# Gates on un-normalised transposed rows with on-chip centred weights; a reordered drain, in a vision-transformer kernel on one core

## The edit

The gate no longer reads normalised rows. `row_T` transposes the row as it stands after the projection, one step earlier than `norm_T` did; the gate weights are centred on chip once, in steps 5 and 6 (TensorE multiplies them by a matrix of 1/192, VectorE subtracts the result), and a new VectorE operation, `scaled`, multiplies the logits by the reciprocal standard deviation before the bias is added. `norm_high` and `norm_low` come a step later in the loop, the gates of tiles 0 to 2 stand ahead of the transposes of step 12, and in the drain the calls of ScalarE, VectorE and TensorE are reordered. GpSimd scatters tiles 1 and 2, where it scattered tile 1 alone, ahead of the power for tiles 7 and 8. Left out of the diff below are new tiles and semaphores, renamed waits, and one memset.

```diff
@@ -56,7 +56,7 @@
     SLOT_TILES = (T + NEXP * (P - 1)) // P
     SLOTS = (NEXP - 1) * T + SLOT_TILES * P
     BLANKS = 3
-    GATES_AT = 12
+    CENTRE_AT, GATES_AT = 5, 12
     KEEP_FROM, KEEP_TO = 2, 9
     WAVES = [(0, 5), (5, 7), (7, TT)]
...
@@ -82,7 +82,8 @@
 
         proj_bank = [score_bank[:, SG * NTOK:SG * NTOK + E]] * (TT - 4) + [lin_bank[0][:, 0, 0:E], lin_bank[1][:, 0, 0:E], score_bank[:, 0:E], head_bank[:, 1, 0:E]]
 
-        xnT_bank = [probT_bank[:, 256:512]] * 4 + [lin_bank[1][:, 0, 0:256]] + [probT_bank[:, 256:512]] * (TT - 6) + [lin_bank[0][:, 0, 0:256]]
+        rowT_bank = [probT_bank[:, 256:512]] * 4 + [lin_bank[1][:, 0, 0:256], probT_bank[:, 256:512], head_bank[:, 0, 0:256], probT_bank[:, 256:512], lin_bank[0][:, 0, 0:256]]
+        centre_bank = score_bank[0:EC, SG * NTOK + E:SG * NTOK + E + 4]
         emb_bank = [head_bank[:, 0], head_bank[:, 1], score_bank[:]] * 2 + [head_bank[:, 0], head_bank[:, 1], head_bank[:, 0]]
         xqT_bank = probT_bank[0:EC].bitcast(BF16)[:, 0:2 * 3 * P].rearrange("p (c n) -> p c n", c=2)
         up_bank = [lin_bank[i // 2][:, i % 2] for i in range(4)]
...
-        xnT = sb("xnT", [EC, 3, 2, P])
+        rowT = sb("rowT", [EC, 3, 2, P])
         gate_w = sb("gate_w", [EC, 2, NEXP])
+        gate_c = sb("gate_c", [EC, 2, NEXP])
+        averager = sb("averager", [EC, EC])
...
@@ -443,10 +448,10 @@
                 scale(t)
             scatter(0, 0, 1)
             scale(6)
-            scatter(0, 1, 2)
+            scatter(0, 1, 3)
             pool.wait_ge(var_ok, 2 * TT)
             gp.tensor_tensor(rstd[:, 7:TT], veps[:, 7:TT], nhalf[:].to_broadcast([P, 2]), ALU.pow).then_inc(rstd_ok, 2)
-            scatter(0, 2, 5)
+            scatter(0, 3, 5)
             scatter(1, 5, 7)
             scatter(2, 7, TT)
 
...
@@ -576,34 +581,32 @@
                     output(i - 2)
                 for x in lin_groups(i)[1:]:
                     linear(x)
-                if i < STEPS - 1:
-                    for t in tiles_at(i, 2):
-                        norm_high(t)
+                for t in tiles_at(i, 3):
+                    norm_high(t)
                 if i >= 1:
                     probs_T(i - 1)
-                for t in tiles_at(i, 3):
-                    norm_T(t)
+                for t in tiles_at(i, 2):
+                    row_T(t)
                 for n in splits_at(i):
                     split_high(n)
 
             exponential(15)
             output(13)
-            norm_T(4)
             probs_T(14)
+            output(14)
             norm_high(4)
             probs_T(15)
-            output(14)
             output(15)
+            row_T(5)
+            row_T(6)
             norm_high(5)
             split_high(12)
+            norm_high(6)
+            row_T(7)
+            row_T(8)
             split_high(13)
-            norm_high(6)
-            norm_T(5)
-            norm_T(6)
             norm_high(7)
             norm_high(8)
-            norm_T(7)
-            norm_T(8)
             split_high(14)
             split_high(15)
 
...
@@ -799,13 +802,25 @@
                 t0, t1 = WAVES[w]
                 return slice(t0, t1), t1 - t0
 
+            def centre_gate():
+                dve.wait_ge(gate_in, 32)
+                dve.wait_ge(centre_ps, 1)
+                d.tensor_tensor(gate_c[:], gate_w[:], centre_bank.unsqueeze(1).to_broadcast([EC, 2, NEXP]),
+                                ALU.subtract).then_inc(gate_c_ok, 1)
+
+            def scaled(w):
+                ts, n = wave(w)
+                dve.wait_ge(gate_ps, ts.stop)
+                dve.wait_ge(rstd_ok, TT + ts.stop)
+                d.tensor_tensor(logit[:, ts], gate_bank[:, ts], each_expert(rstd[:, ts], n), ALU.mult).then_inc(scaled_ok, 1)
+
             def biased(w):
                 ts, n = wave(w)
                 if w == 0:
                     dve.wait_ge(gate_in, 32)
                     dve.wait_ge(const_ok, NCONST)
-                dve.wait_ge(gate_ps, ts.stop)
-                d.tensor_tensor(logit[:, ts], gate_bank[:, ts], each_tile(gate_b[:], n), ALU.add).then_inc(logit_ok, 1)
+                dve.wait_ge(scaled_ok, w + 1)
+                d.tensor_tensor(logit[:, ts], logit[:, ts], each_tile(gate_b[:], n), ALU.add).then_inc(logit_ok, 1)
 
             def best_of(w):
                 ts, n = wave(w)
...
@@ -885,7 +900,6 @@
             def norm(t):
                 dve.wait_ge(rstd_ok, TT + t + 1)
                 if t >= 2:
-                    dve.wait_ge(xnT_ps, t - 1)
                     dve.wait_ge(xlo_ok, t - 1)
                 d.tensor_scalar(xn[:, t % 2], row[:, t, 0:E], mv[:, t, 0:1], rstd[:, t:t + 1],
                                 ALU.subtract, ALU.mult).then_inc(xn_ok, 1)
...
@@ -904,6 +918,8 @@
                     dve.wait_ge(pr_ps, t + 1)
                 if new:
                     row_max(i)
+                if i == CENTRE_AT + 1:
+                    centre_gate()
                 if old:
                     row_sum(p)
                 if new:
...
@@ -934,7 +950,7 @@
                     norm(t)
                 if i == STEPS - 1:
                     clip_probs(p)
-                for t in tiles_at(i, 3):
+                for t in tiles_at(i, 4):
                     norm_low(t)
                 if old and i < STEPS - 1:
                     clip_probs(p)
...
@@ -954,20 +970,20 @@
             row_sum(14)
             less_max(15)
             inverse(14)
+            scaled(0)
             product(14)
+            biased(0)
             clip_probs(14)
+            best_of(0)
             row_sum(15)
+            marked(0)
             inverse(15)
+            ranked(0)
             product(15)
+            best_rank(0)
+            clip_probs(15)
+            picked(0)
             clip_outputs(6)
-            clip_probs(15)
-            norm_low(4)
-            biased(0)
-            best_of(0)
-            marked(0)
-            ranked(0)
-            best_rank(0)
-            picked(0)
             project(5)
             row_moments(5)
             placed(0)
...
@@ -975,36 +991,39 @@
             summed(0)
             guard(5, TT + 5)
             slotted(0)
-            clip_outputs(7)
-            norm(5)
             project(6)
             row_moments(6)
-            norm_low(5)
+            norm_low(4)
             variance(6, TT + 6)
+            clip_outputs(7)
             guard(6, TT + 6)
+            norm(5)
             project(7)
             row_moments(7)
+            norm(6)
             variance(7, TT + 7)
-            norm(6)
             project(8)
             row_moments(8)
-            norm_low(6)
+            norm_low(5)
             variance(8, TT + 8)
             dve.wait_ge(aggr_ok, 2 * TT)
             d.tensor_scalar(veps[:, 7:TT], mv[:, 7:TT, 1], EPS, None, ALU.add).then_inc(var_ok, 2)
-            norm(7)
-            norm(8)
+            norm_low(6)
+            scaled(1)
             biased(1)
             best_of(1)
             marked(1)
             ranked(1)
+            norm(7)
             best_rank(1)
+            norm(8)
             picked(1)
-            norm_low(7)
-            norm_low(8)
             placed(1)
             summed(1)
             slotted(1)
+            norm_low(7)
+            norm_low(8)
+            scaled(2)
             biased(2)
             best_of(2)
             marked(2)
...
@@ -1144,9 +1163,9 @@
                 if p >= 1:
                     pe.wait_ge(aT_ok, p)
 
-                for t in tiles_at(p, 3):
-                    if p < STEPS:
-                        pe.wait_ge(xnT_ok, t + 1)
+                for t in tiles_at(p, 2):
+                    if t < 4:
+                        pe.wait_ge(rowT_ok, t + 1)
 
                 pe.wait_ge(xqT_ok, min(max(2, p + 2), CHUNKS))
                 dst = probT_bank[:, 0:HT // 2].bitcast(BF16)
...
@@ -1191,25 +1210,34 @@
                               stop=m == HB - 1)
                 last.then_inc(pr_ps, 1)
 
-            def norm_T(t):
-
-                if 1 <= t < TT - 1:
-                    pe.wait_ge(xnT_ok, t)
-                pe.wait_ge(xn_ok, t + 1)
+            def row_T(t):
+
+                if 1 <= t < TT - 1 and t != 6:
+                    pe.wait_ge(rowT_ok, t)
+                pe.wait_ge(h2_ok, t + 1)
+                if t == 6:
+                    pe.wait_ge(o_int, PAIRS)
                 for c in range(2):
-                    last = nc.tensor.transpose(xnT_bank[t][0:EC, c * P:(c + 1) * P],
-                                               xn[:, t % 2, c * EC:(c + 1) * EC], ident[:])
-                last.then_inc(xnT_ps, 1)
+                    last = nc.tensor.transpose(rowT_bank[t][0:EC, c * P:(c + 1) * P],
+                                               row[:, t, c * EC:(c + 1) * EC], ident[:])
+                last.then_inc(rowT_ps, 1)
+
+            def centre_gate():
+                pe.wait_ge(gate_in, 32)
+                pe.wait_ge(const_ok, NCONST)
+                for c in range(2):
```

(79 more changed lines are left out.)

## What the kernel has to compute

```python
h = tok(x, proj_w, proj_b)                       # patch embedding, width 192
h = h + attn(layernorm(h))                       # 12 heads of 64, all operands fake-quantised
u = layernorm(h)                                 # (h - mean) / sqrt(var + 1e-5)
gate_logits = einsum('bte,en->btn', u, Wg) + bg  # 4 experts
top = argmax(gate_logits, axis=-1)
h = h + y[top]                                   # y: W1 (192x768), gelu, W2 (768x192) of the chosen expert
```

## The kernel as it stood

| | us |
|---|---|
| median of 3 runs | 174.68 |
| lowest and highest | 173.70, 174.91 |
| profiled execution, its own time | 175.13 |
| profiled execution, span in the trace | 173.3 |

### One profiled run, no edit

One profiled execution on the slowest core, in us unless ns is written; L12 is line 12 of the kernel. 1 busy time (PEld: TensorE's weight loads), 2 busy tenths in 40 slices (PEclk: granted clock), 3 DMA queues, 4 the chain that ended last, 5 costly groups with the idle time before them and its releaser, 6 DMA issues.

```text
span 173.3 us, 5210 instructions
## 1 busy us (share of the span) xinstructions
PE 139.3 (80%) x1846; PEld 110.2 (64%) x1846; DVE 131.2 (76%) x395; ACT 118.6 (68%) x232; POOL 43.3 (25%) x104
## 2 busy tenths in 40 slices
PE   0498589998699969977869996933899999999950
PEld 0496577955456536545557765821289999999940
DVE  2637565999958899989999979569986676767650
ACT  8924457589678997999999745730187777768610
POOL 7215333341000030101011007765000332432242
PEclk9999999999557999999996555555899999999996
DMA  3799999999999999300000001344594010001000
GB/s 88 290 294 274 296 393 214 224 221 325 368 371 369 366 372 410 144 4 0 4 0 4 0 6 55 116 155 160 158 335 154 23 37 26 26 12 48 5 26 24
DMA packets 12921, 27.72 MB, mean 160 GB/s; under 512 B 1744, under 2 KB 8666, under 8 KB 12896
## 3 DMA queue, kind: packets, MB, share of 16 engines
q1 hardware_dynamic: 11744, 24.41, 44.9%
q0 software_dynamic: 1152, 2.97, 4.7%
HBM read 15.39 MB, written 12.29 MB: 160 GB/s over the span
## 4 chain that ended last, share of the span: by engine, by line
PE 39%; DVE 24%; issue 14%; DMA 8%; ACT 7%; SPq 4%; POOL 1%; DVEq 0%; ACTq 0%; POOLq 0%
PE lin_bank L1345 12%; DMA patches<-in_patches 8%; PE head_bank L1084 3%; PE head_bank L1357 3%; PE head_bank L1365 3%; PE head_bank L1358 3%; PE lin_bank L1113 3%; DVE w L737 3%; PE lin_bank L1212 2%; DVE mx L742 2%; DVE early L737 2%; DVE q L670 2%; DVE aint L861 2%; ACT vint L492 2%; SPq L324 2%
## 5 line engine op out<-in xcount | busy, mean ns | idle before, releaser
L631 ACT ACTIVATE q<-lin_bank,b 128x128 f32<-128x128 f32 x72 | 24.6, 370 | 8.0 <-PE lin_bank L1345 7.5
L1345 PE MATMUL lin_bank<-q,w 128*128 128x128 f16 x360 | 29.6, 219 | 0.3 <-DVE early L737 0.3
L1345 PEld LDWEIGHTS lin_bank<-q,w 128*128 x360 | 23.7, 98 | 0.8 <-issue 0.6
L1084 PE MATMUL head_bank<-proj_w,patches 128*128 128x192 f32 x84 | 16.7, 356 | 8.5 <-DMA patches<-in_patches 8.5
L1084 PEld LDWEIGHTS head_bank<-proj_w,patches 128*128 128x128 f32 x84 | 15.2, 208 | 9.1 <-issue 6.6
L428 POOL TENSOR_TENSOR rstd<-veps,nhalf 128x1 f32<-128x1 f32 x7 | 4.6, 663 | 59.9 <-DVE veps L688 59.9
L1357 PE MATMUL head_bank<-early,q 128*128 x72 | 17.7, 246 | 0.5 <-DVE q L1060 0.5
L1365 PE MATMUL head_bank<-early,q 128*128 x72 | 17.7, 246 | 0.0
L1358 PE MATMUL head_bank<-early,q 128*128 x72 | 17.7, 246 | 0.0
L1055 DVE CAST q<-q 128x384 f16<-128x384 f32 x24 | 9.2, 383 | 11.3 <-ACT q L631 10.8
L492 ACT ACTIVATE vint<-lin_bank,fac 128x768 int16<-128x768 f32 x16 | 14.4, 905 | 4.5 <-PE lin_bank L1113 4.4
(11 more groups left out here) (157 smaller groups left out, 352.1 us busy)
## 6 DMA issues: line engine op xcount, KB each, us to landing
slots<-blank SPq DMA_DIRECT2D x3, 2938.0 KB, 22.4
patches<-in_patches SPq DMA_DIRECT2D x9, 384.0 KB, 12.3
early<-in_ww SPq DMA_DIRECT2D x3, 576.0 KB, 11.4
patches<-in_w SPq DMA_DIRECT2D x4, 384.0 KB, 12.3
patches<-in_w SPq DMA_DIRECT2D x8, 192.0 KB, 13.9
patches<-in_w SPq DMA_DIRECT2D x2, 576.0 KB, 10.8
v<-slots SPq DMA_DIRECT2D x5, 226.0 KB, 4.3
patches<-slots SPq DMA_DIRECT2D x4, 226.0 KB, 4.8
```

Source lines behind the costliest of these rows:

```text
L631: a.activation(g[:, j % 2, m], up_bank[n % 4][:, 0:P], ACT.Gelu, scale=1.0 / WSCALE, bias=b1[:, bass.ds(e, 1), m]).then_inc(g_ok, 1)
L1084: last = mm(emb_bank[t][:, 0:E], patches[:, t, kc], proj_w[:, kc], start=kc == 0, stop=kc == KE - 1)
L1345: last = mm(up_bank[n % 4][:, 0:P], up_weights(j, part, m), xT[:, j % 3, piece], start=x == 0, stop=x == len(PASSES) - 1)
```

## Timing with the edit

New time over old: 1.0163, so slower.

| | before | after |
|---|---|---|
| median, us (10 runs each) | 174.42 | 177.05 |
| lowest to highest, us | 172.33 to 175.20 | 175.67 to 180.96 |
| ratio to before, 95% interval | | 1.0163 [1.0113, 1.0213] |
| profiled execution, its own time | 175.13 | 175.11 |
| profiled execution, span | 173.3 | 173.4 |

The change made the kernel 1.6% slower. The time of one and the same kernel moves with the clock that TensorE is granted (the kernel before took 171.42 to 176.72 us over all its runs here, at a mean clock of 0.905 to 0.842), and runs more than 1.5% above the fastest of their kernel are left out of the ratios. The two profiled executions took the same time although the medians are 2.63 us apart, so their spans can't be compared as they stand. The page of the changed kernel, the lines that answer to those of before: busy time, slices, chain.

What follows compares the result with a forecast made beforehand. Bound: the drain between attention steps and expert stage, through the last slot numbers. Terms +2.8 + 0.5 + 0.5 + 0.2 - 0.9 = +3.1 us, shaded to +2.6, gave 177.3 us, range 175.0 to 179.5.

Steps and rivals of the forecast that it cites:

- VectorE stands still for 2.8 us: Head of the drain: VectorE, scaling wave 0 before pair 14's probabilities, waits for tile 4's gate from about 97.1 to 99.9 us.
- Later waits add 0.5 us, the scaling 0.2: Drain: count and clip waits add 0.5 us; the scaling itself, 3 x 0.2 us, partly hides and is counted as 0.2.
- The tail gains 0.9 us: Drain's tail: gates of tiles 5 and 6 follow the last projection 1.7 us earlier, their one-hots only about 0.9 us earlier.
- Three gates ahead of the transposes in step 12 cost 0.5 us: Step 12: gates (1.57 us) precede the probability transposes, 0.6 us fills a wait; ScalarE about 1 us later, 0.5 counted.
- The end moves one for one with the last slot numbers: Drain to expert stage: scatters with slot reload and VectorE's weight splits both hang on the last slot numbers, ready at 116.45 us.
- The other side: TensorE keeps the granted clock at 1.0: Drain: gates and projections halve, standstill 1.5 us, tail gains over 3 us, about 172.5 us; faster by over 1% given 0.11.
- the terms for the drain: Drain: standstill +2.8 us, count and clip waits +0.5, scaling +0.2, tail -0.9.
- what earlier low halves and the new order might give back: Whole sum: possible gain from earlier low halves and the new order of the steps, for which +3.1 us was shaded to +2.6.

## Review

### Why the kernel became slower, as predicted, and which terms were off

The time forecast was 177.3 us; 177.05 us was measured, a ratio of 1.0163 [1.0113, 1.0213] to the kernel before.

The main cause is an order that makes two in-order engines wait for one another at the head of the drain. VectorE was given the scaling of wave 0 ahead of the probabilities of pair 14; the scaling needs the gate of tile 4; TensorE had projection 5 and that gate ahead of the transposes of pair 14. VectorE stood still for 2.23 us, and the probabilities, attention and output of pairs 14 and 15, on which the last projections wait, moved behind it. With VectorE's part of the order alone put back, the standstill was gone and the kernel took 1.0031 [0.9985, 1.0077] of the time before, so most of the loss was gone; and the kernel before, given an order of this kind at the drain's head and nothing else of the change, stood still for 3.18 us and took 1.0265 [1.0192, 1.0339]. The order is needed for most of the loss, and such an order is enough by itself for a loss of this size. It is not an exact copy of the changed order, though: in that kernel the attention of pair 14 also stands behind the transposes of pair 15, and from pair 15 to the last slot numbers it lost 3.24 us where the change lost 1.88.

Point by point:

- *VectorE stands still for 2.8 us.* Right in kind, 0.6 us too large: 2.23 us. The prediction laid attention 13, projection 5 and gate 4 end to end (0.51 + 1.14 + 1.02 us by the trace of before); their records overlap, and from the start of the attention to the end of the gate it was 2.28 us (94.89 to 97.17), and it started sooner behind the subtraction (0.46 us instead of 0.83).
- *Later waits add 0.5 us, the scaling 0.2.* Too large. Pair 14's probabilities began 2.29 us later behind VectorE's subtraction of the maximum for pair 15 (2.88 instead of 0.59 us), and the last projection ended 2.54 us later behind it (12.49 instead of 9.95 us), so only 0.25 us came in between. Waits of 1.48 us for the count and 1.06 us for projection 7 did appear on VectorE, but nearly all of them in place of work that now stands elsewhere in its order.
- *The tail gains 0.9 us.* The tail, from the end of the last projection to the last slot numbers, went from 9.63 to 8.97 us, a gain of 0.66 us. The mechanism held: gates 5 and 6 began 0.20 us ahead of the end of projection 8, not 2.03 us after it. The one-hots of tiles 5 and 6 even came 1.33 us sooner behind that end, but the forecast took their gain for the gain of the last slot numbers, and from those one-hots on the changed kernel needed 5.53 us where 4.86 had been enough.
- *Three gates ahead of the transposes in step 12 cost 0.5 us.* The term was mis-sized in the trace: +1.22 us between the subtractions of pairs 12 and 15. ScalarE's exponential 13 came 1.21 us later behind pair 12's subtraction (6.39 instead of 5.18 us), where about 1 us was forecast, but the whole of it reached pair 15 and not half. With the gates of tiles 0 to 2 put back behind the transposes of step 12 that stretch was 0.81 us shorter; in that execution the clock also fell 1.1 us later, and in two executions, one of either placing, in which it fell at nearly the same moment (3.8 and 3.9 us behind pair 12's subtraction), the placing was worth 0.13 us. So the forecast priced an order, and part of what the trace shows is the moment at which the clock fell. The kernel's time with these gates put back was 1.0168 [1.0072, 1.0264], no less than with the change; and put back beside the whole head it brought nothing either (1.0052 against 1.0037). What this placing costs in time stays open; by these ratios it is a small part at most.
- *The end moves one for one with the last slot numbers.* Nearly: the expert stage began 10.21 us behind them instead of 9.74. In that execution the twelve matmuls that fill the wait took 5.28 us instead of 4.44, with the granted clock still at 0.50 in the window of 122 to 124 us.
- *The other side: TensorE keeps the granted clock at 1.0.* It didn't. The clock fell to 0.50 between 87 and 88 us, 3.5 us behind pair 12's subtraction of the maximum (before 4.3 us), and stayed there through the drain.

The sum: the terms for the drain were too large (2.6 us net where the trace has 1.88 us), the one for step 12 too small (0.5 us where it has 1.22 us). The two errors cancel: the trace has 3.10 us for both together, the forecast 3.1 us before 0.5 us was taken off for what earlier low halves and the new order might give back, and no run shows such a gain. The medians are 2.63 us apart, less than the trace's 3.57 us up to the expert stage, and that difference was not traced. That the total fell on the measured one is in part luck. The spans of the profiled executions would have hidden all of it: 173.3 and 173.4 us, because the one of before ran at a granted clock of 0.50 from about 44 to 54 us and lost 2.9 us there.

### What to carry to other kernels

Before an operation is moved forward on one engine, ask on which engine its input is produced, and what stands ahead of that producer in its own queue; if the thing that the moved operation now stands in front of feeds that same queue, the two engines wait for each other in turn. Put an early consumer where its producer is surely done, not where it would be nice to have the result. When two executions differ in granted clock, compare stretches between the same instructions, never spans.

### What the runs showed of the hardware

TensorE was granted half its clock (1.2 instead of 2.4 GHz) from about 44 to 54 us in the profiled execution of the kernel before and not in that of the changed one, and the stretch from pair 3 to pair 5 took 10.71 against 7.82 us. That it is the clock and not the kernel, other executions show: the same loop of the kernel before took 7.81 us in one whose clock stayed at 1.00 there, and the loop of the changed kernel took 10.83 us in one that was at 0.50 from about 44 to 54 us. TensorE was also granted the full clock again for some microseconds of the drain (about 104 to 111 and 104 to 107 us) in both runs of the changed kernel with the whole head of the drain in the old order, and in none of the other four; the trace of the kernel before, whose head has that order too, doesn't show it. A change of 1% can't be read from one execution.

VectorE's cast of slot numbers, 0.17 us by itself, took 0.42 and 0.32 us in the kernel before, and both times ended within 0.01 us of the end of GpSimd's scatter beside it (113.33 and 116.46 us). In the other trace with this tail, the kernel before with the head of its drain reordered, they took 0.41 and 0.32 us and again ended with the scatter. VectorE's and then GpSimd's timeline of the kernel before:

```profile
112.90 0.42 DVE L849 CAST slot<-slot_f 128x2 int32<-128x2 f32 x1
```

```profile
112.36 0.97 POOL L438 DMA_INDIRECT slots<-row,slot  x1 [0.30 <-issue]
...
115.49 0.97 POOL L438 DMA_INDIRECT slots<-row,slot  x1 [0.30 <-issue]
```

The Trainium skill, "SBUF — State Buffer", section "SBUF: two separate sides", says that VectorE and GpSimd take a shared pair of ports in turn, with a copy of fp32 from SBUF to SBUF among the operations that need it, and that the one that comes second waits for the whole instruction of the other. The stretched casts agree with this, if a cast from fp32 to int32 counts as such a copy, which no run here shows. VectorE's and GpSimd's timeline of the changed kernel show a case that doesn't:

```profile
111.45 0.17 DVE L864 CAST slot<-slot_f 128x2 int32<-128x2 f32 x1
```

```profile
111.07 0.97 POOL L443 DMA_INDIRECT slots<-row,slot  x1 [0.30 <-issue]
```

This cast took 0.17 us inside a scatter that the trace shows from 111.07 to 112.04 us. By this measurement a scatter doesn't hold VectorE for all the time that its record covers. The free cast began 0.38 us behind the start of the scatter (0.36 to 0.39 us in all six traces of the changed kernel's tail, 0.17 us each time), the stretched ones 0.54 to 0.65 us behind it; where in between the hold begins was not tried.
